# Pairwise products on eight cores: one head load with all of B, two loads behind it, and pair 0 stored in three pieces

## The chip, the cores and the metric

The kernel runs on the eight cores of one Trainium2 chip as one program. Each core works on its own 64 of the 512 batch rows, and no core talks to another. The metric is the device time of the slowest core in microseconds (us), lower is better.

## The reference

For each batch row b there are 32 features of 64 numbers in A and in B, and one 64 x 64 matrix W for each feature. A is projected feature by feature, and every projected feature is multiplied elementwise with every feature of B:

```
proj = einsum('bfe,fde->bfd', inputs_A, W)          # (512, 32, 64)
p    = proj[:, :, None, :] * inputs_B[:, None, :, :]
y    = p.reshape(512, 32*32, 64)                     # float32
```

All is float32. The output is 512 x 1024 x 64 numbers, 134 MB, of which one core writes 16.78 MB; it reads 1.57 MB.

## The kernel before

**Layout.** The 32 projected features are taken as 16 pairs (PAIRS = 16); h = 0, 1 is the feature within a pair. The 128 partitions hold on the input side of the projection the two features of a pair, 64 elements each. On its output side they hold the 64 batch rows twice: the upper and the lower half stand for the first and the last 16 features of B (G = 16). So for pair j, the partition p holds both projected features in PSUM (2 x 64 numbers), and B's 16 x 64 numbers beside them in SBUF, and the product is 2 x 16 x 64 = 2048 numbers a partition, 1024 KB a pair.

**Loads.** SyncE issues four in a row without a wait: `head` (A and W of pair 0 and the first 4 of B's 16 features, 192 KB), `b_rest` (the other 12, 384 KB), `aw_near` (A and W of pairs 1 to 3, 192 KB) and `aw_far` (pairs 4 to 15, 768 KB). Each has a semaphore of its own.

**Doubling.** GpSimd waits for `aw_far` and copies A of pairs 4 to 15 twice side by side into `a_twice`, so that one matmul of those pairs fills both halves of the output partitions. Pairs 0 to 3 do without: each feature takes two matmuls there, one for each half.

**Projection.** TensorE works through four groups of pairs, GROUPS = (0), (1 to 3), (4 to 7), (8 to 15). Each group has PSUM banks of its own. It waits for `head`, `aw_near`, and for the doubling ahead of group 2, and each group ends with one increment of `proj_ready`. One float32 matmul shows as two MATMUL rows in the trace.

**Products.** VectorE waits for the group, then makes the pieces in order: PIECES cuts pair 0 into a piece with B's first 4 features (512 numbers a partition) and one with the other 12 (1536), ahead of which it waits for `b_rest`; each later pair is one piece of 2048.

**Stores.** ScalarE waits for each piece in turn and issues its store; SyncE waits at the end for all 17. The products have an SBUF place each, so nothing ever waits for a store but the end of the program. The loads go out on SyncE's DMA queue and the stores on ScalarE's.

Of the kernel before, what the change touches and what calls it, by code (L numbers as in the profile page):

```python
# [5 lines left out]
F32 = mybir.dt.float32  # L6
# [2 lines left out]
CORES = 8  # L9
P = 128  # L10
E = 64
PSUM_BANK = 512

G = 16
HEAD_G = 4
PAIRS = 16
ROWS = 64


PIECES = [(0, 0, HEAD_G), (0, HEAD_G, G)] + [(j, 0, G) for j in range(1, PAIRS)]


GROUPS = (range(0, 1), range(1, 4), range(4, 8), range(8, 16))


def piece_spans():

    spans, at = [], 0  # L30
    for _, g0, g1 in PIECES:
        spans.append((at, at + 2 * (g1 - g0) * E))
        at = spans[-1][1]
    return spans


def projected_pairwise_products(nc, head, b_rest, aw_near, aw_far, out):
    SPANS = piece_spans()
    NEAR = aw_near.shape[1]
    AW = ROWS + E  # L40
    FAR = 1 + NEAR

    with ExitStack() as ctx:  # L43
        def sb(name, shape):
            return ctx.enter_context(nc.sbuf_tensor(name, shape, F32))

        def sem(name):
            return ctx.enter_context(nc.semaphore(name))


        head_sb = sb("head_sb", [P, AW + G * E])
        aw_sb = sb("aw_sb", [P, PAIRS - 1, AW])

        a_twice = sb("a_twice", [P, PAIRS - FAR, 2, ROWS])
        products = sb("products_sb", [P, SPANS[-1][1]])

        ps_proj = ctx.enter_context(nc.psum_tensor("ps_proj", [P, len(GROUPS), 2, PSUM_BANK], F32))

        head_loaded = sem("head_loaded")
        b_rest_loaded = sem("b_rest_loaded")  # L60
        aw_near_loaded = sem("aw_near_loaded")
        aw_far_loaded = sem("aw_far_loaded")
        a_doubled = sem("a_doubled")
        proj_ready = sem("proj_ready")
        products_ready = sem("products_ready")
        stored = sem("stored")

        block = ctx.enter_context(nc.Block())

        @block.sync  # L70
        def _(sp):
            in_head = AW + HEAD_G * E
            sp.dma_start(head_sb[:, 0:in_head], head[:, :]).then_inc(head_loaded, 16)  # L73
            sp.dma_start(head_sb[:, in_head:], b_rest[:, :]).then_inc(b_rest_loaded, 16)  # L74
            sp.dma_start(aw_sb[:, 0:NEAR, :], aw_near[:, :, :]).then_inc(aw_near_loaded, 16)
            sp.dma_start(aw_sb[:, NEAR:, :], aw_far[:, :, :]).then_inc(aw_far_loaded, 16)
            sp.wait_ge(stored, 16 * len(PIECES))

        @block.scalar
        def _(act):  # L80
            for n, (a, z) in enumerate(SPANS):
                act.wait_ge(products_ready, n + 1)
                place = out[a * P:z * P].rearrange("(p c) -> p c", p=P)
                act.dma_start(place, products[:, a:z]).then_inc(stored, 16)

        @block.gpsimd
        def _(pool):
            pool.wait_ge(aw_far_loaded, 16)
            once = aw_sb[:, NEAR:, 0:ROWS].rearrange("p j (o r) -> p j o r", o=1)
            nc.gpsimd.tensor_copy(  # L90
                a_twice[:, :, :, :],
                once.to_broadcast([P, PAIRS - FAR, 2, ROWS])).then_inc(a_doubled, 1)

        @block.tensor
        def _(pe):
            for q, pairs in enumerate(GROUPS):
                if q == 0:
                    pe.wait_ge(head_loaded, 16)
                elif q == 1:
                    pe.wait_ge(aw_near_loaded, 16)  # L100
                elif q == 2:
                    pe.wait_ge(a_doubled, 1)
                for k, j in enumerate(pairs):
                    for h in range(2):
                        rows = slice(h * E, (h + 1) * E)
                        if j == 0:
                            a, w = head_sb[rows, 0:ROWS], head_sb[rows, ROWS:AW]
                        else:
                            a, w = aw_sb[rows, j - 1, 0:ROWS], aw_sb[rows, j - 1, ROWS:AW]
                        if j >= FAR:  # L110
                            both = a_twice[rows, j - FAR, :, :].rearrange("p o r -> p (o r)")
                            last = nc.tensor.matmul(ps_proj[:, q, h, k * E:(k + 1) * E],  # L112
                                                    both, w, start=True, stop=True)
                            continue
                        for half in range(P // ROWS):
                            last = nc.tensor.matmul(  # L116
                                ps_proj[half * ROWS:(half + 1) * ROWS, q, h, k * E:(k + 1) * E],
                                a, w, start=True, stop=True)
                last.then_inc(proj_ready, 1)

        @block.vector
        def _(dve):
            def multiply(n, q, k):
                _, g0, g1 = PIECES[n]
                a, z = SPANS[n]
                shape = [P, 2, g1 - g0, E]
                proj = ps_proj[:, q, :, k * E:(k + 1) * E].rearrange("p h (o e) -> p h o e", o=1)
                b = head_sb[:, AW + g0 * E:AW + g1 * E].rearrange("p (o g e) -> p o g e", o=1, e=E)
                nc.vector.tensor_tensor(  # L129
                    products[:, a:z].rearrange("p (h g e) -> p h g e", h=2, e=E),  # L130
                    proj.to_broadcast(shape), b.to_broadcast(shape),
                    ALU.mult).then_inc(products_ready, 1)

            n = 0
            for q, pairs in enumerate(GROUPS):
                dve.wait_ge(proj_ready, q + 1)
                for k, j in enumerate(pairs):
                    while n < len(PIECES) and PIECES[n][0] == j:
                        if n == 0:
                            dve.wait_ge(head_loaded, 16)  # L140
                        elif n == 1:
                            dve.wait_ge(b_rest_loaded, 16)
                        multiply(n, q, k)
                        n += 1


# [40 lines left out]
```

## Time and profile before

| | |
|---|---|
| median of 3 runs | 59.03 us (58.55 to 59.09) |
| the profiled execution's own time | 59.03 us |
| its span, slowest core (core 3) | 57.2 us; the eight cores 56.5 to 57.2 |
| VectorE busy | 35.4 us (62%), 17 instructions |
| TensorE busy | 6.8 us (12%) |
| GpSimd busy | 1.7 us (3%) |
| DMA | 18.35 MB in 3024 packets, 321 GB/s over the span |

The span runs from the first to the last instruction of the core; the device time has 1.8 us more around it. Times within the trace are counted from the span's start. In the profile, q1 is the DMA queue of SyncE's loads and q10 that of ScalarE's stores; "SPq" and "ACTq" are the instructions that issue them.

### The profile page before, as it was taken

The numbers are of one execution on the slowest core, as the hardware profiler recorded it, in microseconds if no ns is written. First come the engines' busy times: TensorE is split into PE (matmuls) and PEld (weight loads), VectorE is DVE, ScalarE is ACT, GpSimd is POOL, SyncE is SP. The second block draws the span as 40 slices with busy tenths as digits, with TensorE's granted clock in tenths as the row PEclk, the third lists the DMA queues.
The fourth block names the chain that finished last, engine by engine and source line by source line (L and its number), as shares of the span: only waits on it lengthen the run. The fifth ranks groups of instructions, "written<-read, shape, count | busy, mean of one in ns | idle before, by whom it ended". The sixth has DMA issues, their size and how long they took to land.

```text
span 57.2 us, 228 instructions; the slowest of 8 cores (56.5 to 57.2 us)
## 1 busy us (share of the span) xinstructions
PE 6.8 (12%) x80; PEld 6.2 (11%) x80; DVE 35.4 (62%) x17; POOL 1.7 (3%) x5
## 2 busy tenths in 40 slices
PE   0030410099960000000000000000000000000000
PEld 0020400099950000000000000000000000000000
DVE  0009679999999999999999999999300000000000
POOL 1000001800000000000000000000000000000000
DMA  0696799999999999999999999999999999999940
GB/s 0 164 291 113 235 312 428 448 402 384 367 355 344 355 367 349 349 355 361 355 332 361 361 361 349 355 338 349 349 344 361 344 361 361 338 344 361 361 155 11
DMA packets 3024, 18.35 MB, mean 321 GB/s; under 512 B 336, under 2 KB 592, under 8 KB 1104
## 3 DMA queue, kind: packets, MB, share of 16 engines
q10 hardware_dynamic: 2448, 16.78, 82.5%
q1 hardware_dynamic: 576, 1.57, 10.5%
HBM read 1.57 MB, written 16.78 MB: 321 GB/s over the span
## 4 chain that ended last, share of the span: by engine, by line
DVE 54%; DMA 8%; DVEq 4%; PE 2%; SPq 1%; issue 0%
DVE products_sb L129 54%; DMA aw_sb<-aw_near 8%; DVEq L43 4%; PE ps_proj L116 2%; SPq L74 1%; SPq L73 1%
## 5 line engine op out<-in xcount | busy, mean ns | idle before, releaser
L129 DVE TENSOR_TENSOR products_sb<-ps_proj,head_sb 128x2048 f32<-128x2048 f32 (+2 forms) x17 | 35.4, 2155 | 5.1 <-PE ps_proj L116 5.1
L112 PE MATMUL ps_proj<-aw_sb,a_twice 64*128 64x64 f32 x48 | 5.4, 420 | 3.9 <-POOL a_twice L90 3.9
L112 PEld LDWEIGHTS ps_proj<-aw_sb,a_twice 64*128 64x128 f32 x48 | 5.2, 328 | 4.1 <-POOL a_twice L90 4.1
L90 POOL COPY a_twice<-aw_sb 128x1536 f32<-128x1536 f32 x1 | 1.5, 1462 | 9.4 <-DMA aw_sb<-aw_far 9.4
L116 PE MATMUL ps_proj<-aw_sb 64*64 64x64 f32 x24 | 0.9, 320 | 2.2 <-DMA aw_sb<-aw_near 2.2
L116 PEld LDWEIGHTS ps_proj<-aw_sb 64*64 64x64 f32 x24 | 0.7, 216 | 2.4 <-DMA aw_sb<-aw_near 2.4
L116 PE MATMUL ps_proj<-head_sb 64*64 64x64 f32 x8 | 0.5, 339 | 3.8 <-DMA head_sb<-head 3.8
L116 PEld LDWEIGHTS ps_proj<-head_sb 64*64 64x64 f32 x8 | 0.3, 203 | 3.8 <-DMA head_sb<-head 3.8
L157 POOL MEMSET const-float32-0.0<- 128x1 f32 x1 | 0.1, 98 | 0.2 <-issue 0.2
L157 POOL MEMSET const-bfloat16-1.0<- 128x1 bf16 x1 | 0.1, 101 | 0.0
L157 POOL MEMSET const-uint8-127<- 128x1 uint8 x1 | 0.1, 101 | 0.0
L157 POOL MEMSET const-float32-1.0<- 128x1 f32 x1 | 0.1, 98 | 0.0
## 6 DMA issues: line engine op xcount, KB each, us to landing
products<-products_sb ACTq DMA_DIRECT2D x15, 1024.0 KB, 11.2
aw_sb<-aw_far SPq DMA_DIRECT2D x1, 768.0 KB, 7.7
products<-products_sb ACTq DMA_DIRECT2D x1, 768.0 KB, 5.9
head_sb<-b_rest SPq DMA_DIRECT2D x1, 384.0 KB, 3.7
products<-products_sb ACTq DMA_DIRECT2D x1, 256.0 KB, 5.6
head_sb<-head SPq DMA_DIRECT2D x1, 192.0 KB, 3.0
aw_sb<-aw_near SPq DMA_DIRECT2D x1, 192.0 KB, 4.8
```

Source lines behind the costliest of these rows:

```text
L43: with ExitStack() as ctx:
L73: sp.dma_start(head_sb[:, 0:in_head], head[:, :]).then_inc(head_loaded, 16)
L74: sp.dma_start(head_sb[:, in_head:], b_rest[:, :]).then_inc(b_rest_loaded, 16)
L90: nc.gpsimd.tensor_copy(a_twice[:, :, :, :], once.to_broadcast([P, PAIRS - FAR, 2, ROWS])).then_inc(a_doubled, 1)
L112: last = nc.tensor.matmul(ps_proj[:, q, h, k * E:(k + 1) * E], both, w, start=True, stop=True)
L116: last = nc.tensor.matmul(ps_proj[half * ROWS:(half + 1) * ROWS, q, h, k * E:(k + 1) * E], a, w, start=True, stop=True)
L129: nc.vector.tensor_tensor(products[:, a:z].rearrange("p (h g e) -> p h g e", h=2, e=E), proj.to_broadcast(shape), b.to_broadcast(shape), A ...
L157: nc = bacc.Bacc("TRN2", target_bir_lowering=False, num_devices=CORES)
```

## The change

The head load now holds A and W of pair 0 and all 16 features of B (576 KB). Right behind it SyncE issues `near` (A and W of pairs 1 to 7, 448 KB), then it waits until the head is in and issues `far` (pairs 8 to 15, 512 KB). The four loads become three.

Pair 0 is made and stored in three pieces in place of two: the first feature (h = 0) with B's features 0 to 7 and then 8 to 15 (512 numbers a partition each), and the second feature (h = 1) with all 16 (1024). TensorE signals the two features of pair 0 apart, so that VectorE can begin after the first. There are 18 stores.

GpSimd doubles A of pairs 4 to 7 when `near` is in and of pairs 8 to 15 when `far` is in; TensorE waits for the first ahead of group 2 and for the second ahead of group 3. The matmuls of all groups are the ones of before. The host arranges the inputs and the output to fit.

```diff
-PIECES = [(0, 0, HEAD_G), (0, HEAD_G, G)] + [(j, 0, G) for j in range(1, PAIRS)]
+PIECES = ([(0, 0, 1, 0, 8), (0, 0, 1, 8, G), (0, 1, 2, 0, G)]
+          + [(j, 0, 2, 0, G) for j in range(1, PAIRS)])
...
+FAR = 8
+DOUBLED = 4
...
         def _(sp):
-            in_head = AW + HEAD_G * E
-            sp.dma_start(head_sb[:, 0:in_head], head[:, :]).then_inc(head_loaded, 16)
-            sp.dma_start(head_sb[:, in_head:], b_rest[:, :]).then_inc(b_rest_loaded, 16)
-            sp.dma_start(aw_sb[:, 0:NEAR, :], aw_near[:, :, :]).then_inc(aw_near_loaded, 16)
-            sp.dma_start(aw_sb[:, NEAR:, :], aw_far[:, :, :]).then_inc(aw_far_loaded, 16)
+            sp.dma_start(head_sb[:, :], head[:, :]).then_inc(head_loaded, 16)
+            sp.dma_start(aw_sb[:, 0:FAR - 1, :], near[:, :, :]).then_inc(near_loaded, 16)
+
+            sp.wait_ge(head_loaded, 16)
+            sp.dma_start(aw_sb[:, FAR - 1:, :], far[:, :, :]).then_inc(far_loaded, 16)
             sp.wait_ge(stored, 16 * len(PIECES))
...
         def _(pool):
-            pool.wait_ge(aw_far_loaded, 16)
-            once = aw_sb[:, NEAR:, 0:ROWS].rearrange("p j (o r) -> p j o r", o=1)
-            nc.gpsimd.tensor_copy(
-                a_twice[:, :, :, :],
-                once.to_broadcast([P, PAIRS - FAR, 2, ROWS])).then_inc(a_doubled, 1)
+            def double(j0, j1):
+                once = aw_sb[:, j0 - 1:j1 - 1, 0:ROWS].rearrange("p j (o r) -> p j o r", o=1)
+                return nc.gpsimd.tensor_copy(
+                    a_twice[:, j0 - DOUBLED:j1 - DOUBLED, :, :],
+                    once.to_broadcast([P, j1 - j0, 2, ROWS]))
+
+            pool.wait_ge(near_loaded, 16)
+            double(DOUBLED, FAR).then_inc(a_doubled, 1)
+            pool.wait_ge(far_loaded, 16)
+            double(FAR, PAIRS).then_inc(a_doubled, 1)
...
         def _(pe):
...
+            pe.wait_ge(head_loaded, 16)
+            quadrants(0, 0, head_sb[:, 0:AW], 0).then_inc(proj_ready, 1)
+            quadrants(0, 0, head_sb[:, 0:AW], 1).then_inc(proj_ready, 1)
+            pe.wait_ge(near_loaded, 16)
+            for k, j in enumerate(GROUPS[1]):
+                for h in range(2):
+                    last = quadrants(1, k, aw_sb[:, j - 1, :], h)
+            last.then_inc(proj_ready, 1)
+            for q in (2, 3):
+                pe.wait_ge(a_doubled, q - 1)
...
         def _(dve):
...
+            dve.wait_ge(head_loaded, 16)
+            dve.wait_ge(proj_ready, 1)
+            multiply(0, 0, 0)
+            multiply(1, 0, 0)
+            dve.wait_ge(proj_ready, 2)
+            multiply(2, 0, 0)
+            for q in (1, 2, 3):
+                dve.wait_ge(proj_ready, q + 2)
+                for k, j in enumerate(GROUPS[q]):
+                    multiply(j + 2, q, k)
```

`quadrants(q, k, aw, h)` issues the two matmuls of one feature, one for each half of the output partitions, as the loop over `half` did.

## Rows read from the trace of the kernel before

**Rows 1.** The page: busy us, and DMA share and GB/s in 40 slices of 1.43 us.

```profile
PE 6.8 (12%) x80; PEld 6.2 (11%) x80; DVE 35.4 (62%) x17; POOL 1.7 (3%) x5
...
DMA  0696799999999999999999999999999999999940
GB/s 0 164 291 113 235 312 428 448 402 384 367 355 344 355 367 349 349 355 361 355 332 361 361 361 349 355 338 349 349 344 361 344 361 361 338 344 361 361 155 11
```

**Rows 2.** Windows, core 3: stretch, its us, busy us (instructions), clock, DMA share, GB/s.

```profile
8.00:13.00 5.00, 1.66 (x16) 1.66 (x16) 5.00 (x3) 1.46 (x1) 1.00 1.03 424
13.00:55.00 42.00, 3.73 (x36) 3.54 (x34) 27.54 (x13) 0.00 (x0) 1.00 1.01 351
0.00:7.00 7.00, 1.00 (x28) 0.81 (x32) 2.35 (x2) 0.20 (x4) 1.00 0.65 157
1.00:2.00 1.00, 0.00 (x0) 0.00 (x0) 0.00 (x0) 0.00 (x0) 1.00 0.22 29
```

**Rows 3.** Timeline, core 3: start, length, instructions, idle time before them and its releaser.

```profile
0.74 0.37 SPq L73 DMA_DIRECT2D head_sb<-head  x1
...
2.10 0.43 SPq L76 DMA_DIRECT2D aw_sb<-aw_far  x1
...
3.76 0.49 PE L116 MATMUL ps_proj<-head_sb 64*64 64x64 f32 x8 [3.76 <-DMA head_sb<-head]
...
5.05 35.86 ACTq L84 DMA_DIRECT2D products<-products_sb  x17
...
6.49 0.92 PE L116 MATMUL ps_proj<-aw_sb 64*64 64x64 f32 x24 [2.23 <-DMA aw_sb<-aw_near]
7.48 33.06 DVE L129 TENSOR_TENSOR products_sb<-ps_proj,head_sb 128x2048 f32<-128x2048 f32 x15 [0.80 <-PE ps_proj L116]
9.83 1.46 POOL L90 COPY a_twice<-aw_sb 128x1536 f32<-128x1536 f32 x1 [9.38 <-DMA aw_sb<-aw_far]
```

**Rows 4.** DMA queues, core 3, windows 7 to 8 and 8 to 9 us: packets, MB.

```profile
q10 hardware_dynamic: 1, 0.00, 0.5%
...
q10 hardware_dynamic: 97, 0.21, 53.7%
```

**Rows 5.** b_rest, issue to landing: cores 3 and 5 (DMA issues), core 0 (chain).

```profile
head_sb<-b_rest SPq DMA_DIRECT2D x1, 384.0 KB, 3.7
...
head_sb<-b_rest SPq DMA_DIRECT2D x1, 384.0 KB, 3.4
...
1.16 5.01 DMA head_sb<-b_rest
```

**Rows 6.** Groups by line and shape, core 3: busy us, mean ns of one.

```profile
L129 DVE TENSOR_TENSOR products_sb<-ps_proj,head_sb 128x2048 f32<-128x2048 f32 x15 | 33.1, 2280 | 0.8 <-PE ps_proj L116 0.8
L112 PE MATMUL ps_proj<-aw_sb,a_twice 64*128 64x64 f32 x48 | 5.4, 420 | 3.9 <-POOL a_twice L90 3.9
...
L129 DVE TENSOR_TENSOR products_sb<-ps_proj,head_sb 128x1536 f32<-128x1536 f32 x1 | 1.7, 1748 | 0.0
...
L129 DVE TENSOR_TENSOR products_sb<-ps_proj,head_sb 128x512 f32<-128x512 f32 x1 | 0.7, 692 | 4.3 <-PE ps_proj L116 4.3
```

**Rows 7.** Timeline of VectorE on core 1, pairs 1 to 15.

```profile
8.56 33.06 DVE L129 TENSOR_TENSOR products_sb<-ps_proj,head_sb 128x2048 f32<-128x2048 f32 x15 [2.06 <-PE ps_proj L116]
```

**Rows 8.** Windows, core 1.

```profile
10.00:12.00 2.00, 0.89 (x8) 0.89 (x10) 2.00 (x2) 1.06 (x1) 1.00 0.67 279
12.00:16.00 4.00, 4.00 (x42) 4.00 (x42) 4.00 (x3) 0.00 (x0) 1.00 1.04 416
```

**Rows 9.** Windows, core 6.

```profile
10.00:12.00 2.00, 0.81 (x8) 0.81 (x9) 2.00 (x2) 1.13 (x1) 1.00 1.04 432
12.00:16.00 4.00, 4.00 (x42) 4.00 (x40) 4.00 (x2) 0.00 (x0) 1.00 1.01 360
```

**Rows 10.** Cores: span, mean granted clock of TensorE.

```profile
core 1: 57.0 us, clock 1.000
...
core 6: 56.8 us, clock 1.000
```

More of the change, by code:

```diff
@@ L11, with projected_pairwise_products @@
 E = 64
-PSUM_BANK = 512
 G = 16
-HEAD_G = 4
 PAIRS = 16
 ROWS = 64
-PIECES = [(0, 0, HEAD_G), (0, HEAD_G, G)] + [(j, 0, G) for j in range(1, PAIRS)]
+AW = ROWS + E
+PSUM_BANK = 512
+PIECES = ([(0, 0, 1, 0, 8), (0, 0, 1, 8, G), (0, 1, 2, 0, G)]
+          + [(j, 0, 2, 0, G) for j in range(1, PAIRS)])
 GROUPS = (range(0, 1), range(1, 4), range(4, 8), range(8, 16))
+FAR = 8
+DOUBLED = 4
 def piece_spans():
     spans, at = [], 0
-    for _, g0, g1 in PIECES:
-        spans.append((at, at + 2 * (g1 - g0) * E))
+    for _, h0, h1, g0, g1 in PIECES:
+        spans.append((at, at + (h1 - h0) * (g1 - g0) * E))
         at = spans[-1][1]
     return spans
-def projected_pairwise_products(nc, head, b_rest, aw_near, aw_far, out):
+def projected_pairwise_products(nc, head, near, far, out):
     SPANS = piece_spans()
-    NEAR = aw_near.shape[1]
-    AW = ROWS + E
-    FAR = 1 + NEAR
     with ExitStack() as ctx:
@@ L52, in projected_pairwise_products @@
         aw_sb = sb("aw_sb", [P, PAIRS - 1, AW])
-        a_twice = sb("a_twice", [P, PAIRS - FAR, 2, ROWS])
+        a_twice = sb("a_twice", [P, PAIRS - DOUBLED, 2, ROWS])
         products = sb("products_sb", [P, SPANS[-1][1]])
@@ L59, in projected_pairwise_products @@
         head_loaded = sem("head_loaded")
-        b_rest_loaded = sem("b_rest_loaded")
-        aw_near_loaded = sem("aw_near_loaded")
-        aw_far_loaded = sem("aw_far_loaded")
+        near_loaded = sem("near_loaded")
+        far_loaded = sem("far_loaded")
         a_doubled = sem("a_doubled")
@@ L94, in _, with quadrants @@
+            pool.wait_ge(near_loaded, 16)
+            double(DOUBLED, FAR).then_inc(a_doubled, 1)
+            pool.wait_ge(far_loaded, 16)
+            double(FAR, PAIRS).then_inc(a_doubled, 1)
         @block.tensor
         def _(pe):
[L96 to L103, printed above, removed]
+            def quadrants(q, k, aw, h):
+                rows = slice(h * E, (h + 1) * E)
+                for half in range(2):
+                    last = nc.tensor.matmul(
+                        ps_proj[half * ROWS:(half + 1) * ROWS, q, h, k * E:(k + 1) * E],
+                        aw[rows, 0:ROWS], aw[rows, ROWS:AW], start=True, stop=True)
+                return last
@@ L104, in _ @@
                     for h in range(2):
                         rows = slice(h * E, (h + 1) * E)
[L106 to L118, printed above, removed]
+                        last = nc.tensor.matmul(
+                            ps_proj[:, q, h, k * E:(k + 1) * E],
+                            a_twice[rows, j - DOUBLED, :, :].rearrange("p o r -> p (o r)"),
+                            aw_sb[rows, j - 1, ROWS:AW], start=True, stop=True)
@@ L153 @@
     batch, F, _ = A.shape
-    near = len(GROUPS[1])
     spans = piece_spans()
     nc = bacc.Bacc("TRN2", target_bir_lowering=False, num_devices=CORES)
-    head = nc.dram_tensor("head", (P, ROWS + E + HEAD_G * E), F32, kind="ExternalInput").ap()
-    b_rest = nc.dram_tensor("b_rest", (P, (G - HEAD_G) * E), F32, kind="ExternalInput").ap()
-    aw_near = nc.dram_tensor("aw_near", (P, near, ROWS + E), F32, kind="ExternalInput").ap()
-    aw_far = nc.dram_tensor("aw_far", (P, PAIRS - 1 - near, ROWS + E), F32, kind="ExternalInput").ap()
+    head = nc.dram_tensor("head", (P, AW + G * E), F32, kind="ExternalInput").ap()
+    near = nc.dram_tensor("near", (P, FAR - 1, AW), F32, kind="ExternalInput").ap()
+    far = nc.dram_tensor("far", (P, PAIRS - FAR, AW), F32, kind="ExternalInput").ap()
     out = nc.dram_tensor("products", (P * spans[-1][1],), F32, kind="ExternalOutput").ap()
-    projected_pairwise_products(nc, head, b_rest, aw_near, aw_far, out)
+    projected_pairwise_products(nc, head, near, far, out)
     W_cols = W.reshape(PAIRS, 2, E, E).transpose(1, 3, 0, 2).reshape(P, PAIRS, E)
```

36 lines of the change are left out of this document (12 added, 24 removed).

## Prediction

> **What bounds the kernel now.** I read the page first, from the top: the busy shares, then the line of DMA under them. VectorE is busy 62% of the span and TensorE 12%, so neither fills it, while the DMA line stands at 9 from the sixth slice to the last but one [rows 1]. The stores are 16 pairs of 1024 KB, 16.78 MB; the loads are 1.57. The question is therefore when the stores start, at what rate they run and whether they ever lack data. The page's chain of waits names VectorE for 54%, but it follows the last producers back; VectorE's last product is done at 7.48 + 33.06 = 40.5 us and the stores go on to about 55.2 [rows 2, 3], so a faster VectorE would win nothing.
>
> The windows give the rates [rows 2]. From 13 to 55 us the core moves 351 GB/s with its DMA engines busy throughout; from 8 to 13 us it moves 424 GB/s. Before that there is a lull: 113 GB/s in the slice from 4.3 to 5.7 us [rows 1], though the loads have long been issued. The windows by queue say when the stores begin [rows 4]: q1 is the queue of SyncE's loads, q10 that of ScalarE's stores. Between 7 and 8 us q10 has one packet, between 8 and 9 us 97, so the first store reaches the DMA engines at F = 8.0 us, although it was issued at 5.05 [rows 3]. In between, the engines were moving loads, the far one above all, which was issued at 2.10 and landed just before the doubling at 9.83 [rows 3].
>
> So the end is made of F, the stores' bytes, and a tail. The stores are 16.78 MB: 16.78 / 0.351 = 47.8 us after F, that is 55.8, and about 1.4 us until the last landing and the end of the span make 57.2. The early 424 GB/s does not show in that sum because it makes good what the ramp behind F lacked (between 8 and 9 us the stores moved only 0.21 MB) [rows 4]. The profiled execution took 59.03 us, 1.83 more than its span of 57.2, and 59.03 is also the median of the runs shown (58.55 to 59.09).
>
> **The change, part by part.**
>
> *The head load* grows from 192 to 576 KB, exactly the bytes of the old head and b_rest together, on the same queue and in the same place. b_rest, issued at 1.16, landed on this core at 1.16 + 3.7 = 4.86 us; over the eight cores the same sum goes from 1.16 + 3.4 = 4.56 (core 5) to 1.16 + 5.01 = 6.17 (core 0), the middle at 5.1 [rows 5]. The last ones are those whose b_rest fell into the lull. I take 5.1 for the new head, against 3.76 at which TensorE started before, with bounds 4.5 and 6.2.
>
> *The first store.* TensorE's 8 rows for pair 0 took 0.49 us [rows 3]; VectorE now waits for half of them, some 0.25, plus 0.07 for the hand-over. The first piece has 512 elements a partition, as before: 0.69 us [rows 6]. So the first store is issued at 5.1 + 0.32 + 0.69 + 0.03 = 6.15 instead of 5.05, 1.1 us later (bounds: 5.55 and 7.25). What hides this is the far load ahead of it in the DMA engines. With nothing ahead, a DMA needs about 1.0 us from its issue to its first packets (the head: issued at 0.74, and only 29 GB/s between 1 and 2 us) [rows 2, 3]. 6.15 + 1.0 = 7.15 is still before 8.0, so F does not move; at the late bound it is 8.25, 0.25 later.
>
> *The loads behind it.* near is 448 KB, pairs 1 to 7, issued behind the head at about 1.15; far is 512 KB, pairs 8 to 15, issued when the head is in, at 5.15 instead of 2.10, so its packets are there at about 6.15. On SyncE only far stands behind that wait, and the closing wait. Total bytes are unchanged, and the engines have work in between: head and near are 1.05 MB, and the core had moved 157 GB/s x 7 us = 1.10 MB by 7 us [rows 2]. So loading ends as before; with a head at 6.2, far's packets come at 7.25, some 0.3 us after near has run dry, which puts F at 8.3. One issue less on SyncE (four to three) is off the path. Cost taken: 0.1 us on F, bounds 0 and 0.5.
>
> *VectorE's start.* Pair 0 is now three operations. From 0.69 us for 512 elements and 1.75 for 1536 [rows 6], 1024 elements cost about 1.22, so 0.69 + 0.69 + 1.22 = 2.60 against 2.44: 0.16 more of fixed cost. VectorE is through with pair 0 at 5.42 + 2.60 = 8.0. But pairs 1 to 3 now wait for a load of 448 KB: it is complete only when 1.05 MB are read, at about 6.8 us, and lands some 0.7 later, at 7.5. (That lag from before: group 1 started at 6.49 and needed the first 0.79 MB; by then 1.10 - 0.5 x 0.235 = 0.98 MB had moved, 0.19 MB or 0.8 us more) [rows 1 to 3]. TensorE's group 1 takes 0.96 more, so pair 1 starts at 8.5 on VectorE instead of 7.48, and its store is issued one product of 2.28 us later, at 10.8 instead of 9.8. The three stores of pair 0 hold 1.05 MB, which 424 GB/s empty in 2.5 us, by 10.5; pair 1's packets come at 11.8. That is a **hole** of about 1.3 us, 0.55 MB, that the profiled core did not have.
>
> *What the hole costs.* Core 1 had such a hole before: its pair 1 started at 8.56 on VectorE [rows 7], and from 10 to 12 us it moved 279 GB/s where core 6 moved 432, 0.31 MB less. From 12 to 16 us it then moved 416 where core 6 had dropped to 360, 0.22 MB more [rows 8, 9]. Its span was 57.0, core 6's 56.8, and the profiled core's, without such a hole, 57.2 [rows 10]. So a core held back early is allowed the high rate for longer and comes back to the same line. I take the new hole at zero in the same way: 0.55 MB at 424 - 351 = 73 GB/s are regained in 7.5 us, by about 20 us, and VectorE feeds it: 1.05 MB each 33.06 / 15 = 2.20 us are 477 GB/s [rows 3]. Were nothing regained, it would cost 0.55 / 0.351 = 1.6 us.
>
> The Trainium skill (HBM Reference, Specifications) says that a core that streams alone gets about 425 GB/s and each of two that share a memory about 358. The trace agrees on 351 with all cores storing, yet shows 424 on this core while its partner stores too. Its page DMA: Bandwidth & Descriptors (Rules for kernel authors) asks for at least 1 MiB per DMA, which speaks against storing pair 0 in three; in this trace the store of 256 KB meets engines already busy, and I add nothing for it.
>
> *Doubling and TensorE, one answer: hidden.* Doubling, 1.46 us for 12 pairs [rows 3], is split: 0.5 us for pairs 4 to 7, at about 8.0; pairs 8 to 15 1.0 us when far lands, at about 9.9. TensorE's 16 rows of group 2 at 5.4 / 48 = 0.112 us [rows 6] end at 8.5 + 1.8 = 10.3, needed at 8.5 + 3 x 2.20 = 15.1; group 3's 32 rows end at 10.9 + 3.6 = 14.5, needed at 23.9. Far could land 9 us later before VectorE waited, and the group 1 matmuls wait for near, not far. One store more is one issue of 0.34 us on ScalarE, idle otherwise.
>
> **The rivals.**
>
> *The hole is not made good (slower).* It decides as soon as the missing bytes exceed what the memory allows to be caught up; the trace shows 0.31 MB caught up without a trace in the end, nothing larger, and all cores would have the hole at once, while core 1's partner had none. If only 0.3 of 0.55 MB come back, 0.25 / 0.351 = 0.7 us is lost, 59.9; if nothing, 60.7. For it: the sizes above; against it: the rows of core 1.
>
> *The head lands late (slower).* If the lull catches the one large head on the slowest core, it lands at 6.2; F is 8.3 to 8.5, and pair 1 is no later than before it. 0.4 us: 59.4 to 59.6, with a larger hole 60.
>
> *The first store no longer queues behind far (faster).* Before, far was issued 2.95 us ahead of it; now only 1.0. If a late far lets the store pass, or if the lull of 4 to 6 us shrinks with fewer loads outstanding, F is 7.2: 0.8 us less, 58.2. Against it: far still has its lead, and before, the store had been waiting for two microseconds (5.05 + 1.0 to 8.0) while loads alone were served. The Trainium skill (DMA: Bandwidth & Descriptors, Queues, rings and completion order) states that an engine takes turns between the queues that have work; by that the store would begin beside the loads. In this trace q10 has one packet before 8 us, so the measurement speaks against it here.
>
> *The deferral does nothing.* The loads go through one queue in the order of issue, so holding far back cannot bring the head forward. That is already in my forecast.
>
> **How the numbers follow.** 59.03 + 0.1 (F) + 0.1 (the part of a later head that the far load doesn't quite hide on the slowest core) = 59.2. Chances: forecast 0.56 (own range 58.8 to 59.6); stores earlier 0.13, at 58.2; hole not made good 0.22, at 59.9 to 60.7; late head 0.09, at 59.4 to 60. A measurement of this kernel tells about 1% from nothing (0.6 us). Faster 0.13, slower 0.22 plus half of the late head, and a little from the forecast's upper edge, 0.29; the rest, 0.58, within 1%. The range leaves out half of the faster case and the worst of the holes: 58.4 to 60.3.
>
> **What would show each step.** Right: head landed near 5.1 us; first store issued near 6.15, its q10 packets from 8.0; a window near 10.5 to 12 us under 350 GB/s on all cores, then above 400 until 18 us or later, then 351; VectorE's pair 1 near 8.5; span 57.2 to 57.5. Wrong: q10 packets near 7 us (the faster rival); 351 GB/s right after the hole (the slower one); a head at 4.5 us or under, or the lull of 4 to 6 us gone, for then loading itself has changed and all later times shift with it.

## The result and the profile after

The changed kernel took **59.48 us** (median of 9 runs) against 59.03 before: ratio 1.0101, 95% interval 1.0066 to 1.0136. The profiled execution took 59.27 us with a span of 57.5. One of the nine executions (60.69 us) fell into the chip's slower state and is left out of the ratio. The time lies in the forecast's own range, but it did not come about as the forecast's likeliest case said.

The page of the changed kernel, its slowest core: the line of VectorE by itself, and DMA share and GB/s in 40 slices of 1.44 us.

```profile
L135 DVE TENSOR_TENSOR products_sb<-ps_proj,head_sb 128x2048 f32<-128x2048 f32 (+2 forms) x18 | 35.4, 2042 | 6.5 <-PE ps_proj L103 6.5
...
DMA  0498569979999999999999999999999999999980
GB/s 0 83 252 300 129 257 396 382 299 450 371 376 336 336 371 359 342 359 348 359 336 342 353 359 342 353 348 365 331 336 353 353 353 353 359 325 359 399 336 6
```

Against [rows 1] two things stand out. The middle is the same, but near the end there is a slice of 399 GB/s, above the common 351. And VectorE's only idle time is the 6.5 us ahead of its first product: the gap ahead of pair 1 is gone. The spans tell the rest. Before they were 56.5 to 57.2 us; after, in pairs (0 and 1, 2 and 3, ...):

```profile
core 0: 57.4 us, clock 1.000
core 1: 55.7 us, clock 1.000
core 2: 55.2 us, clock 1.000
core 3: 57.5 us, clock 1.000
core 4: 57.5 us, clock 1.000
core 5: 55.3 us, clock 1.000
core 6: 55.5 us, clock 1.000
core 7: 57.3 us, clock 1.000
```

In each pair one core now ends about 2 us ahead of the other; which of the two changes from run to run. The timeline of core 4, a late one (start, length, instructions, idle time before):

```profile
5.89 0.33 SPq L74 DMA_DIRECT2D aw_sb<-far  x1
...
5.92 0.49 PE L103 MATMUL ps_proj<-head_sb 64*64 64x64 f32 x8 [5.92 <-DMA head_sb<-head]
6.52 35.38 DVE L135 TENSOR_TENSOR products_sb<-ps_proj,head_sb 128x512 f32<-128x512 f32 x18 [6.52 <-PE ps_proj L103]
...
7.01 0.92 PE L103 MATMUL ps_proj<-aw_sb 64*64 64x64 f32 x24 [0.60 <-DMA aw_sb<-near]
...
7.24 35.03 ACTq L82 DMA_DIRECT2D products<-products_sb  x18
```

and of its partner, core 5:

```profile
4.38 0.33 SPq L74 DMA_DIRECT2D aw_sb<-far  x1
...
4.40 0.49 PE L103 MATMUL ps_proj<-head_sb 64*64 64x64 f32 x8 [4.40 <-DMA head_sb<-head]
5.01 35.38 DVE L135 TENSOR_TENSOR products_sb<-ps_proj,head_sb 128x512 f32<-128x512 f32 x18 [5.01 <-PE ps_proj L103]
5.73 35.03 ACTq L82 DMA_DIRECT2D products<-products_sb  x18
...
5.93 0.92 PE L103 MATMUL ps_proj<-aw_sb 64*64 64x64 f32 x24 [1.03 <-DMA aw_sb<-near]
```

The head is in at 4.4 us on one core and 5.9 on the other, and VectorE, ScalarE and all that follows keep that distance: VectorE's 18 products are one block of 35.38 us on both. Before, TensorE started at 3.76 and the stores at 5.05 [rows 3]. Windows of core 4 (the last two columns are DMA share and GB/s):

```profile
2.00:4.00 2.00, 0.00 (x0) 0.00 (x0) 0.00 (x0) 0.00 (x0) 1.00 0.90 214
6.00:7.50 1.50, 0.90 (x26) 0.71 (x29) 0.98 (x2) 0.48 (x1) 1.00 0.46 95
...
10.50:12.00 1.50, 1.12 (x10) 1.12 (x12) 1.50 (x2) 0.33 (x1) 1.00 0.66 268
12.00:16.00 4.00, 2.56 (x24) 2.37 (x24) 4.00 (x3) 0.00 (x0) 1.00 1.05 420
20.00:50.00 30.00, 0.00 (x0) 0.00 (x0) 21.90 (x10) 0.00 (x0) 1.00 1.01 351
54.00:55.50 1.50, 0.00 (x0) 0.00 (x0) 0.00 (x0) 0.00 (x0) 1.00 0.99 421
```

and of core 5:

```profile
2.00:4.00 2.00, 0.00 (x0) 0.00 (x0) 0.00 (x0) 0.00 (x0) 1.00 0.90 329
6.00:7.50 1.50, 1.50 (x32) 1.38 (x32) 1.50 (x3) 0.55 (x1) 1.00 0.84 238
...
12.00:16.00 4.00, 1.55 (x16) 1.36 (x14) 4.00 (x2) 0.00 (x0) 1.00 1.03 422
20.00:50.00 30.00, 0.00 (x0) 0.00 (x0) 20.39 (x10) 0.00 (x0) 1.00 1.01 358
54.00:55.50 1.50, 0.00 (x0) 0.00 (x0) 0.00 (x0) 0.00 (x0) 1.00 0.00 0
```

Read down: from 2 to 4 us core 5 reads 329 GB/s and core 4 214. From 20 to 50 us both store at nearly the same rate, so the lead of one isn't given back: 1.5 us at the head, 2.2 us at the end of the span. At the end core 5 is through, core 4 goes on alone and is then allowed 421 GB/s, which is the slice of 399 in the page. For those last microseconds the pair moves 421 together where it moved some 700. The queues of core 4 from 8 to 9 us (packets, MB):

```profile
q1 hardware_dynamic: 81, 0.29, 73.3%
q10 hardware_dynamic: 33, 0.07, 17.4%
```

and of core 5 from 7 to 8 us:

```profile
q1 hardware_dynamic: 80, 0.29, 71.1%
q10 hardware_dynamic: 47, 0.10, 24.7%
```

Where F, the begin of the stores, was just before 8 us [rows 4], it is now between 7 and 8 on core 5 and after 8 on core 4, whose q10 has no packet from 7 to 8. On the other three late cores it comes after 8.5.

### The profile page after: what moved, and what is told of

It is laid out like the page before. It is cut to its first block, busy times and chain, and to the rows that moved or that the text cites. A ratio compares the mean times of both kernels' runs of the same rounds, so it can differ in the third digit from the quotient of the medians.

```text
span 57.5 us, 230 instructions; the slowest of 8 cores (55.2 to 57.5 us)
## 1 busy us (share of the span) xinstructions
PE 7.0 (12%) x80; PEld 6.3 (11%) x80; DVE 35.4 (62%) x18; POOL 1.9 (3%) x6
## 4 chain that ended last, share of the span: by engine, by line
DVE 58%; DMA 9%; DVEq 4%; PE 1%; issue 0%
DVE products_sb L135 58%; DMA head_sb<-head 9%; DVEq L42 4%; PE ps_proj L103 1%
## 5 line engine op out<-in xcount | busy, mean ns | idle before, releaser
L88 POOL COPY a_twice<-aw_sb 128x512 f32<-128x512 f32 (+1 forms) x2 | 1.6, 824 | 8.7 <-DMA aw_sb<-near 6.6
```

What stands on the lines that cost most here:

```text
L88: return nc.gpsimd.tensor_copy(a_twice[:, j0 - DOUBLED:j1 - DOUBLED, :, :], once.to_broadcast([P, j1 - j0, 2, ROWS]))
```

## The experiments

For each run, two numbers from the spans of its eight cores are set beside the time: their **mean**, and the **difference** between the two cores of a pair (mean of four pairs, then of the runs). "Highest" is the span of the slowest core, again a mean over the runs. All three come from every execution that the ratio uses, not only the profiled one. Kernels of one group ran on one chip with the kernel before between them; chips differ by up to 0.4 us, so only lines of one group are compared.

| kernel | time us | ratio to before (95%) | mean | difference | highest |
|---|---|---|---|---|---|
| before, first chip | 58.87 | | 56.55 | 0.50 | 57.09 |
| e1_far_at_once | 59.85 | 1.0166 (1.0108 to 1.0223) | 56.64 | 1.92 | 58.02 |
| e2_two_pieces | 59.65 | 1.0165 (1.0085 to 1.0245) | 56.62 | 1.95 | 58.02 |
| e3_before_wait | 59.45 | 1.0117 (1.0048 to 1.0186) | 57.13 | 0.50 | 57.70 |
| e4_far_after_pair0 | 60.91 | 1.0366 (1.0299 to 1.0432) | 58.03 | 1.83 | 59.17 |
| before, second chip | 59.22 | | 56.92 | 0.39 | 57.41 |
| e5_head_split | 59.98 | 1.0109 (1.0067 to 1.0150) | 57.36 | 0.45 | 58.17 |
| e6_near_seven | 59.71 | 1.0081 (1.0049 to 1.0113) | 57.60 | 0.34 | 57.95 |
| e7_hole | 61.47 | 1.0382 (1.0329 to 1.0435) | 59.29 | 0.27 | 59.73 |
| e8_read_again | 62.65 | 1.0585 (1.0535 to 1.0635) | 60.24 | 0.60 | 60.92 |
| before, third chip | 59.07 | | 56.71 | 0.44 | 57.19 |
| e9_big_head_alone | 59.69 | 1.0116 (1.0065 to 1.0168) | 56.75 | 1.29 | 57.88 |
| e10_cut_head_waited_as_one | 59.53 | 1.0086 (1.0051 to 1.0122) | 57.09 | 0.54 | 57.75 |
| e11_group_of_one | 59.04 | 1.0016 (0.9985 to 1.0047) | 56.79 | 0.45 | 57.25 |
| e12_changed_again | 59.45 | 1.0085 (1.0047 to 1.0123) | 56.71 | 1.54 | 57.74 |

**The wait ahead of far.** In the changed kernel:

```diff
-            sp.wait_ge(head_loaded, 16)
             sp.dma_start(aw_sb[:, FAR - 1:, :], far[:, :, :]).then_inc(far_loaded, 16)
```

> The changed kernel with far issued right behind near, without the wait for the head. Theory A (one core of each pair gets its head late, its stores begin late, and the pair's partner ahead of it; the wait adds a lull of the loads between near and far): the lull of 6.0 to 7.5 us on the late cores is gone, their far load is in 0.5 to 1 us earlier, F moves from 8.6-9.2 back to 8.0-8.5 and the time to about 59.0; the head is still late (5.5 to 6.3 us) on half of the cores. Theory B (the wait only defers, the head's size and the hole behind pair 0 cost the 1%): the same time as the changed kernel, 59.4 to 59.6.

The lull is gone as expected: from 6 to 7.5 us the late cores move 242 to 298 GB/s where the changed kernel's move 73 to 118. The time does not follow. It is no lower, the difference stays (1.92), and the head lands at 5.8 to 7.1 us on the four slower cores (5.9 to 6.5 in the changed kernel). So theory A was right on the lull and wrong on its price: it cost nothing. The ratios' intervals (1.0108 to 1.0223 here, 1.0066 to 1.0136 for the changed kernel) overlap, so that the wait helps is not shown.

**The three pieces.** The changed kernel, with this in place of its three pieces (VectorE waits for both features of pair 0 first):

```diff
-PIECES = ([(0, 0, 1, 0, 8), (0, 0, 1, 8, G), (0, 1, 2, 0, G)]
+PIECES = ([(0, 0, 2, 0, 4), (0, 0, 2, 4, G)]
```

> The changed kernel with its loads as they are, and pair 0 in two pieces as before (4 and 12 features of B, both projected features). Both theories: pieces do nothing; the first store has the same 256 KB and is issued 0.25 us later because VectorE waits for both features, F 0 to 0.2 us later, 59.4 to 59.7. If three pieces had cost the 1%, it would fall to 59.0.

59.65: its interval overlaps the changed kernel's, and difference (1.95) and mean (56.62) are those of e1_far_at_once, so the pieces neither cost nor bring anything that four runs can tell.

**The wait in the kernel before.**

```diff
+            sp.wait_ge(head_loaded, 16)
             sp.dma_start(aw_sb[:, NEAR:, :], aw_far[:, :, :]).then_inc(aw_far_loaded, 16)
```

> The kernel before with one part of the change alone: far (12 pairs, 768 KB) is issued when the small head is in. Theory A: the head is in at 3.3 to 4.1 us, b_rest and near keep the engines in work until about 5 to 6, far's packets are there at 5, so no lull is added and F stays near 8.0: 58.9 to 59.2. If the wait for the head by itself costs (theory C), 59.4 or more.

A miss for theory A: 1.2% slower, with the pairs together but all of them later by 0.6 us (57.13 against 56.55). From 5.5 to 7 us core 4 moves 97 GB/s here and 276 before; over the eight cores the mean is 161 against 249. The wait does add a lull, which the expectation had ruled out: far is issued at 3.1 to 4.0 us, and only from 7 us on do the loads move 325 GB/s again. Why it takes that long is open. The same wait that cost nothing in the changed kernel costs 0.6 us in this one.

**far held back further.** In the changed kernel:

```diff
-            sp.wait_ge(head_loaded, 16)
+            sp.wait_ge(products_ready, 3)
```

> The changed kernel with far issued only when VectorE has made all of pair 0. Nothing is then queued ahead of the first store. Theory A (the end is where the last core's stores begin plus about 47.5 us, however the hole behind pair 0 looks): F falls to 6.8 on the early and 8.2 to 8.5 on the late cores, time 58.5 to 59.0. Theory B (the hole isn't made good): VectorE's pair 1 stays where it is, so bytes gained by the early first stores are lost again in a longer hole; 59.4 or more. Theory D (reads and writes together have one line, so the order in which they go doesn't matter): 59.4.

The stores do begin earlier. ScalarE's first issue on core 1 is at 5.68, and its queue from 6 to 7 us shows

```profile
q10 hardware_dynamic: 81, 0.17, 44.1%
```

With no far load ahead of it, the first store reaches the engines about a microsecond after its issue. In the changed kernel core 5 issues its first store at 5.73, and its packets come after 7; before, 5.05 became 8.0. So it was the far load that held it. But the time is 3.7% longer and theory A's end at F + 47.5 is refuted. Core 1 from 8 to 9.5 us:

```profile
8.00:9.50 1.50, 0.52 (x6) 0.33 (x4) 1.50 (x2) 0.00 (x0) 1.00 0.73 94
```

The stores of pair 0 are through, pair 1's are not there yet, and far is read at 94 GB/s.

From here on theory A is: the time is the mean, which follows the bytes that the pair has stored when the last hole ends, plus half of the difference between its cores.

**The head cut in two.** The changed kernel with two loads for its head:

```diff
-            sp.dma_start(head_sb[:, :], head[:, :]).then_inc(head_loaded, 16)
+            sp.dma_start(head_sb[:, 0:in_head], head[:, :]).then_inc(head_loaded, 16)
+            sp.dma_start(head_sb[:, in_head:], b_rest[:, :]).then_inc(b_rest_loaded, 16)
...
             multiply(0, 0, 0)
+            dve.wait_ge(b_rest_loaded, 16)
             multiply(1, 0, 0)
```

> The changed kernel with its head load cut in two: pair 0 and B's features 0 to 7 (320 KB), then B's features 8 to 15 (256 KB); VectorE waits for the second ahead of piece 2. So far, the eight spans of the changed kernel have the same mean as before (56.6) but the two cores of a pair lie 1.7 us apart instead of 0.5. Theory A (the split of the pair comes with the one large load ahead of everything): the difference falls to 0.5 to 1.0, mean 56.6 to 57.1, time 59.0 to 59.3. Rival A2 (it comes with the many bytes read ahead of the first stores, head and near together, however they are cut): the difference stays at 1.5 or more, 59.4 to 59.6.

The difference falls to 0.45, which answers the question: it comes with the one large load. Yet the time is not better. The mean is 0.44 above before. VectorE's pair 1 starts at 8.4 to 9.8 us after a gap of 0.8 to 3.2 us, and core 0 shows the hole that the prediction had put into the changed kernel:

```profile
8.00:10.00 2.00, 2.00 (x38) 1.88 (x34) 1.29 (x1) 1.25 (x2) 1.00 1.05 412
10.50:12.00 1.50, 1.50 (x18) 1.50 (x18) 1.50 (x2) 0.00 (x0) 1.00 0.42 169
12.00:16.00 4.00, 1.95 (x20) 1.76 (x18) 4.00 (x3) 0.00 (x0) 1.00 1.00 399
```

**A larger near alone.** The kernel before with near = pairs 1 to 7 and doubling in two parts:

```diff
-    near = len(GROUPS[1])
+    near = len(GROUPS[1]) + len(GROUPS[2])
```

> The kernel before with another cut between near and far alone: near holds pairs 1 to 7 (448 KB) and far pairs 8 to 15 (512 KB), doubling in two parts as in the changed kernel, all four loads issued at once, pair 0 in two pieces. Theory A: the head is small, so the pair of cores stays together (0.5 us apart); near lands about 1 us later, which puts VectorE's pair 1 at 8 to 9.3 and opens a hole of some 0.3 MB; mean 56.5 to 56.9, time 58.9 to 59.2. Rival A2: the pair comes apart by 1.5 us, 59.4 to 59.6.

The pairs stay together (0.34), so rival A2 is out. Pair 1 starts at 8.7 to 9.3 us on VectorE, and the stores run dry behind pair 0, on core 3 most of all:

```profile
11.00:12.00 1.00, 1.00 (x14) 1.00 (x12) 1.00 (x2) 0.00 (x0) 1.00 0.06 25
```

The eight cores move 86 GB/s in the mean in that microsecond, 0.27 MB a core less than at 351. The time is 59.71 where at most 59.2 was expected, and the mean rises by 0.68 us. 0.68 us x 0.351 = 0.24 MB: nearly the whole hole is lost, although it is smaller than 0.3 MB.

**A hole on purpose.** In the kernel before:

```diff
                     pe.wait_ge(aw_near_loaded, 16)
+                    pe.wait_ge(aw_far_loaded, 16)
```

> The kernel before with a hole made on purpose: TensorE's group 1 waits for far as well, so that VectorE makes pair 1 at about 10.6 instead of 7.5 and its store reaches the DMA engines at about 13.9, 3.3 us after the stores of pair 0 are through, 1.1 to 1.2 MB missing a core. If holes are made good whole, the time is 59.0 with 424 GB/s held until 30 us. If only a fixed amount, some 0.3 MB a core, is made good, as the curves of the five traces so far suggest (all cores leave 424 GB/s after having won back about 0.3 MB), the loss is (1.15 - 0.3 + what the kernel before wins back of its own, 0.3 more) / 0.351, that is 2.4 to 3.3 us: 61.3 to 62.2. If nothing is made good: 62.3 or more.

The time is 61.47, the mean 2.37 above before. On core 3 VectorE makes pair 1 at 11.49:

```profile
10.00:12.00 2.00, 0.97 (x26) 0.81 (x26) 0.51 (x1) 1.46 (x1) 1.00 0.56 230
12.00:14.00 2.00, 2.00 (x20) 2.00 (x20) 2.00 (x2) 0.00 (x0) 1.00 0.03 12
14.00:20.00 6.00, 3.33 (x32) 3.14 (x30) 6.00 (x3) 0.00 (x0) 1.00 0.93 367
20.00:50.00 30.00, 0.00 (x0) 0.00 (x0) 24.55 (x12) 0.00 (x0) 1.00 1.01 351
```

After the hole the core should by the forecast run at 424 until 30 us or so. By 20 us it is at 351. In windows of 1 us over all eight cores, 0.92 MB a core are missing from 11 to 14 us, measured against 351 GB/s, and 0.28 MB are won back afterwards. But the kernel before, which has hardly a hole, also wins back 0.34 MB after 8 us, which make good its slow start. So the amount won back is about the same with and without the hole, and the hole itself is lost nearly whole: 2.37 us x 0.351 = 0.83 MB of the 0.92.

**Reading amid the stores.** The kernel before with a second read of far, into a buffer that nothing uses:

```diff
+            sp.wait_ge(products_ready, 9)
+            sp.dma_start(again_sb[:, :, :], aw_far[:, :, :]).then_inc(read_again, 16)
+            sp.wait_ge(read_again, 16)
```

> The kernel before, which reads far a second time (768 KB into a buffer of its own, used by nothing) when nine products are made, at about 23 us, in the midst of the stores. If reads and stores share one line of 351 GB/s a core, this costs 0.786 / 0.351 = 2.2 us: 61.2. If reads find room beside the stores (the engines can move 424, the memory limits stores alone), it costs 0 to 1 us: 59.0 to 60.0. It prices far's 512 KB in the kernel that held far back until pair 0 was made: 1.5 us by the first, of the 1.9 us by which that kernel was slower.

Both expectations were too low: 3.4 us more, 3.3 in the mean. Core 2:

```profile
20.00:24.00 4.00, 0.00 (x0) 0.00 (x0) 4.00 (x3) 0.00 (x0) 1.00 1.02 363
24.00:26.00 2.00, 0.00 (x0) 0.00 (x0) 2.00 (x2) 0.00 (x0) 1.00 1.09 315
26.00:31.00 5.00, 0.00 (x0) 0.00 (x0) 5.00 (x3) 0.00 (x0) 1.00 1.00 214
31.00:36.00 5.00, 0.00 (x0) 0.00 (x0) 5.00 (x4) 0.00 (x0) 1.00 0.99 363
```

The read is issued at 24.56 us on this core. The queues tell what moves at 214 GB/s, with the engines busy all the time. From 26 to 31 us it is the stores by themselves, with one packet of the read among them:

```profile
q10 hardware_dynamic: 146, 1.07, 99.7%
q1 hardware_dynamic: 1, 0.01, 0.3%
```

The read itself moves later, side by side with the stores, and from 32 to 34 us both together move 341 GB/s:

```profile
q1 hardware_dynamic: 55, 0.34, 49.5%
q10 hardware_dynamic: 57, 0.34, 47.9%
```

It is so on all eight cores: 197 to 225 GB/s from 26 to 28 us with no packet of the read, but 341 to 423 from 32 to 34 us, with 0.29 to 0.41 MB read on each. So the mixture is not slow. What is slow is the time between the read's issue and its first packets; why is open. 0.79 MB read here cost 3.3 us, in which 1.16 MB are stored otherwise. Of these, 2.2 us are the read's own bytes at 351 GB/s, as the first expectation had it, and about 1 us is what remains lost of the slow stretch: some 0.8 MB are missing by 32 us, and 0.43 MB of them are won back by 40. In e4_far_after_pair0 the mean grew by 1.48 us for 0.52 MB read late. How much of that is the read and how much the gap behind pair 0 was not measured apart, and the price here cannot be carried over, as hardly a store was there to be slowed.

**The large head alone.** The kernel before with pair 0 and all of B in one load:

```diff
-            sp.dma_start(head_sb[:, 0:in_head], head[:, :]).then_inc(head_loaded, 16)
-            sp.dma_start(head_sb[:, in_head:], b_rest[:, :]).then_inc(b_rest_loaded, 16)
+            sp.dma_start(head_sb[:, :], head[:, :]).then_inc(head_loaded, 16)
```

> The kernel before with one part of the change alone: pair 0 and all of B come in one load of 576 KB; near (3 pairs), far (12 pairs, all four issues become three, at once), doubling, groups and the two pieces of pair 0 stay. Theory A (the pair comes apart because nothing can begin before 576 KB are in, and one core of the pair gets them 1.5 us later): difference within a pair 1.5 us or more, mean of the eight spans as before within 0.3, time 59.4 to 59.8. If the difference stays at 0.5 and the time at 59.0 to 59.2, it takes the large near load as well.

1.2% slower, mean as before (56.75 against 56.71), difference 1.29, a little under the 1.5 expected. This one part gives the whole of the change's result: the changed kernel on the same chip is 0.85% slower (e12_changed_again, below), and the intervals overlap. The head lands between 4.6 and 7.2 us. Where it lands further apart in a pair, the pair ends further apart: in the profiled execution TensorE starts 1.0, 0.2, 2.3 and 1.6 us apart in the four pairs, and the spans differ by 0.6, 0.2, 2.0 and 1.4, each time with the late core behind.

**Cut, but waited for as one.** The kernel of e5_head_split with

```diff
             pe.wait_ge(head_loaded, 16)
+            pe.wait_ge(b_rest_loaded, 16)
```

and the same on VectorE and SyncE.

> The kernel with the head cut in two (e5_head_split), but TensorE, VectorE and SyncE wait for both parts where they waited for the first. Theory A1 (what parts the cores is when the first store may go, that is waiting for 576 KB): difference 1.5 to 2, as in the changed kernel, 59.5 to 60.0. Theory A2 (what parts them is the form of the one load, 4608 bytes a row in one DMA): the second part lands on all cores within about 1 us of each other as in e5_head_split (4.5 to 5.7 us), difference 0.5 to 0.9.

Difference 0.54: A2 as this expectation has it, the form of the load. The second part lands within 4.5 to 5.0 us on seven cores (6.4 on the eighth). What parts the cores of a pair is 576 KB in one load, not that the first store waits for 576 KB. Nor does that wait show in the mean: it is 0.38 above before, and 0.44 in e5_head_split, which does without the wait. Both kernels have a gap on VectorE ahead of pair 1, on all cores there and on seven here. That is the likely cause of the higher mean; it was not tested apart.

**A try at a faster kernel.** From the kernel before, TensorE hands over pair 1 by itself; pairs 2 and 3 go to pair 0's PSUM banks:

```diff
-GROUPS = (range(0, 1), range(1, 4), range(4, 8), range(8, 16))
+GROUPS = (range(0, 1), range(1, 2), range(2, 4), range(4, 8), range(8, 16))
+BANKS = (0, 1, 0, 2, 3)
...
+                elif q == 2:
+                    pe.wait_ge(products_ready, 2)
```

> A try at a faster kernel, from the kernel before: TensorE hands over pair 1 by itself ahead of pairs 2 and 3 (these go to the PSUM banks of pair 0, once its products are made), so VectorE starts pair 1 some 0.6 us earlier after near has landed. Half of the cores had a hole at 10.5 to 11.5 us. By the theory that holes are only partly made good: mean of the spans 0.1 to 0.5 us lower, ratio 0.992 to 0.999. By the theory of the forecast that holes are made good whole: no change, 0.998 to 1.002.

No change, 1.0016 (0.9985 to 1.0047). I had counted the holes of the kernel before as a loss. In its profiled execution they are too small to tell: from 9 to 15 us 0.15 MB are missing on core 1 and at most 0.02 on any other, 0.02 MB or 0.06 us in the mean, while the interval is 0.3% or 0.2 us to either side. So the run shows only that nothing is to be had here, and not that a small hole is free.

**The changed kernel again.**

> The changed kernel itself, on the chip of the three above and beside the kernel before, to have the eight spans of both on one chip: mean of the spans within 0.3 of before, difference within a pair 1.5 to 2 against 0.5, ratio 1.007 to 1.014. If the mean is 0.5 or more above before, the hole is in it as well and the parting of the pair is only half of the story.

On one chip the means are equal, 56.71 and 56.71, the differences 1.54 and 0.44, and the highest spans 57.74 and 57.19: 0.55 apart, and half of 1.54 - 0.44 is 0.55. That is all of the change's effect. (The highest span lies above mean plus half of the difference in both, by 0.26 us, as the slowest pair is worse than the mean of the four.)

## Why the prediction came out as it did

- **What bounds the kernel** was right: the stores at 351 GB/s, whose start and supply set the end. The sum F + 47.8 + tail is a sum for one core, though; it held only as long as the two cores of a pair went alike.
- **The head load** is the step that failed. I took 5.1 us with bounds 4.5 and 6.2, as one value for all cores. The eight landings, 0.74 plus 3.6 to 5.7 us, were 4.3 to 4.7 on four cores and 5.9 to 6.5 on their partners. Such a split stood already in the landings of b_rest (4.56 to 6.17, [rows 5]); I read them as scatter and took the middle. The first store, forecast for 6.15 us, was issued at 5.7 to 6.0 us on the early cores and at 7.2 to 7.9 on the late ones.
- **F** was to move by 0.1. On the late core 4 the first packets came after 8 us, on core 5 before. The term "F and late head, +0.2" measures +0.55 in the highest span (e12_changed_again), +0.4 to 0.45 in the time. What in fact came is the rival that I gave 0.09, the late head at 59.4 to 59.6, on one core of each pair. Its mechanism had a part that I missed: the partner is early, so the mean stays, and the cost is half of the growth in their difference.
- **The loads behind it.** "Loading ends as before", with no gap, was wrong: with far held back, core 4 moved 95 GB/s from 6 to 7.5 us. It cost nothing (e1_far_at_once), but the same wait in the kernel before cost 0.6 us (e3_before_wait). "The deferral does nothing" is thus true of this kernel's time and not of its trace.
- **VectorE's start.** I had near at 7.5 and pair 1 at 8.5 us. Near landed at 5.9 on core 5 and 7.0 on core 4, in both cases while VectorE was still at pair 0, and VectorE never waited again. The hole of 0.55 MB on all cores did not come: of the eight cores only core 4 was under 350 GB/s from 10.5 to 12 us (268, some 0.12 MB less than at 351). A hole on all cores did come where the head was cut (e5_head_split).
- **What the hole costs.** "Made good whole" is refuted. The high rate gives back 0.24 to 0.43 MB a core, in a kernel without a hole too (0.34), so that a hole is lost nearly whole: 0.83 of 0.92 MB in e7_hole, 0.24 of 0.27 in e6_near_seven. My rows pointed there: of the 0.31 MB that core 1 lacked, 0.22 came back [rows 8, 9], which I took for all. I had the rival at 0.22. Its price of 0.7 us is near what e6_near_seven lost (0.68), but by chance, as the hole there was half as large.
- **Luck.** That the time stayed in the range is in part luck. The sum had a hole of 0.55 MB at nothing. At the price of the later runs it would have cost more than 1 us, and the error did no harm only because the hole did not come.
- **The faster rival** failed as expected: the first store queues behind far. e4_far_after_pair0 shows what it takes to get past it, and that it isn't worth it. The Trainium skill (DMA: Bandwidth & Descriptors, Queues, rings and completion order) has engines take turns between queues. Where far's load and a store were both issued, this case's traces show the store held until the load was nearly through: on core 4 q10 has no packet before 8.5 us, when 0.13 MB of far's 0.52 were left. Once both queues moved, the trace agrees, as with 49.5% and 47.9% in e8_read_again; it is the second queue's first packets that come late.
- **Pieces, doubling, TensorE** at nothing: right (e2_two_pieces; TensorE's group 2 was done by 10.4 us on the last core, 5 us and more before its need).

Open is why one load of 576 KB serves the two cores of a pair so unequally (329 and 214 GB/s from 2 to 4 us) and two loads of 320 and 256 KB seldom do, and what picks the core. The size of a row in the load, 4608 bytes against 2560 and 2048, was not tried by itself. It is inferred that the two cores of a pair share one limit, from the late core's rise to 421 when its partner ends; no run had one core of a pair alone.

## What to carry to other kernels

Where two cores draw on one memory, look at the spans in pairs before the sum: the slowest core's time is the pair's mean plus half of the difference between its cores, and a change can leave the mean alone and still cost. Ahead of a long run of stores, finish the reads; bytes read amid the stores cost here half as much again as the same bytes stored, and the queues, taken apart, show that a third of the price falls due before the read's bytes move. A stretch of high rate behind a gap does not mean that the gap is made good: look whether the same bytes are won back without the gap. Here they were, and a gap of 0.27 MB on all cores cost nearly its full price.

## What the hardware showed that I had not expected

- After a read is issued amid stores, the stores alone fall to some 210 to 220 GB/s for about 4 us, with the engines busy, before the read's packets come in number; then both together move 341 to 423 GB/s (e8_read_again).
- After a gap or at the start, the cores store at about 420 GB/s, both of a pair at once, until 0.24 to 0.43 MB a core are won back in the mean of the eight; then 351. The Trainium skill (HBM Reference, Specifications) gives about 358 GB/s for each of two cores at once and 425 for one alone. The long middle, and the 421 of a core whose partner had ended, agree; 420 and 422 on cores 4 and 5 together from 12 to 16 us do not.
- One load of 576 KB arrived 1 to 2.8 us apart on the two cores of a pair in the same execution, on one pair of e9_big_head_alone only 0.2. Cut in two, its second part arrived 0.5 us apart or less on three pairs of e10_cut_head_waited_as_one and 1.4 on the fourth.
